# The handover from attention to the experts in another order: the last three attention slots and the first nine expert tiles

## What was changed

Nine things are altered.

- ScalarE's load of the GELU table stands behind the copies for tile 1, no longer inside slot 61.
- The last slot has its own buffers: its turned probabilities go to a score buffer, its head output to bank 5.
- The scatters of batch 2 begin at head 8 and not 9. Those of batch 3 stand ahead of all adds of tiles, not behind the first two.
- The rows of tiles 0 to 2 are loaded once the early table and the scatters are there. They go into space that batch 2's xT leaves, which is why xT_h and xT_l are one tile now. The last down weights come behind them.
- VectorE takes the last attention statistics and the residual ahead of the clamp of tile 0.
- The gate and up product of tile 2 goes to bank 5, and that of tile 3 is made in two halves with the turn of the last batch between them.
- The routing, the products and the weighing of tiles 2 to 8 stand in another order on all engines; the plan of the last table follows the gated product of tile 5.
- The ring y has 6 buffers and not 5.
- At the start, ScalarE normalises x ahead of the first split of weights, VectorE takes the first two rotations ahead of the first split of wo, and GpSimd the second sine product ahead of low_qk(3).

The diff at its core; the order of the last tiles on each engine is cut where it only goes on:

```diff
-XG, XT, AR, YR, SUMS, LATE = 9, 2, 3, 5, 3, 3
+XG, XT, AR, YR, SUMS, LATE = 9, 2, 3, 6, 3, 3
...
+        turned = [probT[:, :]] * (SLOTS - 1) + [score[:, 0, :]]
+        ps_oT = [bank[4]] * (SLOTS - 1) + [bank[5]]
-        ps_gu = bank[2:4]
+        ps_gu = [bank[2], bank[3], bank[5]] + [bank[2 + (i + 1) % 2] for i in range(3, TILE_MAX)]
... the loads
             sp.wait_ge(dma_scatter, 16 * (TILES - 2) * TOP)
+            sp.wait_ge(pe_v, (SLOTS - H) // 2)
+            for i in range(3):
+                load_rows(i)
             sp.wait_ge(pe_v, SLOTS // 2)
+            load_dn(H // 2 - 1)
+            load_dn(E - 1)
+            start_sum(2)
             sp.wait_ge(pool_sin, SLOTS)
             sp.wait_ge(dve_rope, SLOTS)
-            sp.wait_ge(pe_s, SLOTS)
-            for i in range(3):
-                load_rows(i)
-            load_dn(H // 2 - 1)
-            load_dn(E - 1)
... GpSimd
-                    if 9 <= h < 13:
-                        scatter(4, h - 9)
-                        scatter(5, h - 9)
+                    if 8 <= h < 12:
+                        scatter(4, h - 8)
+                        scatter(5, h - 8)
...
-            for i in range(2):
-                add_rows(i)
             may_scatter(B - 1)
             for t in (6, 7):
                 for k in range(TOP):
                     scatter(t, k)
-            for i in range(2, EARLY):
+            pool.wait_ge(dma_start, 16 * (B - 1))
+            for i in range(EARLY):
                 add_rows(i)
... ScalarE
-            for n in range(SLOTS):
+            for n in range(SLOTS - 3):
...
-                if n + 3 == SLOTS:
-                    load_table(ACT.Gelu_apprx_sigmoid, 0)
...
+            probT_out(SLOTS - 3)
+            softmax_exp(SLOTS - 1)
+            oT_high(SLOTS - 3)
+            values(SLOTS // 2 - 1)
+            probT_out(SLOTS - 2)
+            probT_out(SLOTS - 1)
+            oT_high(SLOTS - 2)
+            xgT_out(0)
+            oT_high(SLOTS - 1)
+            sc.wait_ge(dve_early_table, 1)
+            sc.wait_ge(dma_gu, 16 * E)
+            experts = {0: place_gu(0)}
             place_tile(1)
-            gelu(0)
+            load_table(ACT.Gelu_apprx_sigmoid, 0)
             place_tile(2)
             place_tile(3)
+            normalise("b", B - 1, xn, x)
+            gelu(0)
             gelu(1)
... VectorE
+            normalise_prob(SLOTS - 2)
+            early_table_out()
+            oT_low(SLOTS - 4)
+            row_max(SLOTS - 1)
+            normalise_prob(SLOTS - 1)
+            oT_low(SLOTS - 3)
             dve.wait_ge(dma_gu, 16 * E)
             experts = {0: place_gu(0)}
+            oT_low(SLOTS - 2)
+            experts[1] = place_gu(1)
             oT_low(SLOTS - 1)
-            experts[1] = place_gu(1)
-            clamp(0, experts[0])
             attn_stats(B - 1)
             experts[2] = place_gu(2)
+            residual(B - 1)
+            experts[3] = place_gu(3)
+            dve.wait_ge(pe_pT, SLOTS)
+            clamp(0, experts[0])
... further down
-            plan_tiles()
             clamp(5, experts[5])
             gated(5)
-            experts[7] = place_gu(7)
-            table_out()
+            plan_tiles()
+            experts[8] = place_gu(8)
             clamp(6, experts[6])
             gated(6)
-            experts[8] = place_gu(8)
+            table_out()
... TensorE
+            scores(SLOTS - 1)
+            turn_prob(SLOTS - 3)
+            v_half(SLOTS // 2 - 1, 1)
+            output_rows(SLOTS - 4)
+            weigh_values(SLOTS - 3)
+            turn_prob(SLOTS - 2)
+            output_rows(SLOTS - 3)
+            turn_prob(SLOTS - 1)
+            weigh_values(SLOTS - 2)
+            pe.wait_ge(dve_rope, SLOTS)
+            turn_tile(0)
+            weigh_values(SLOTS - 1)
+            output_rows(SLOTS - 2)
             turn_tile(1)
+            output_rows(SLOTS - 1)
             gate_up(0)
-            output_rows(SLOTS - 1)
             turn_tile(2)
             gate_up(1)
             turn_tile(3)
             gate_up(2)
-            gate_up(3)
+            gate_up(3, [0])
+            turn_moe(B - 1)
+            gate_up(3, [1])
+            router_logits(B - 1)
+            turn_tile(4)
```

More of the change, by code:

```diff
@@ L122, in block_kernel @@
         scopes.append(ExitStack())
-        xT_h = part("xT_h", [P, 2, KM, T], F32R)
-        xT_l = part("xT_l", [P, 2, KM, T], F32R)
+        xT_parts = part("xT_parts", [P, 2, 2, KM, T], F32R)
+        xT_h, xT_l = xT_parts[:, :, 0, :, :], xT_parts[:, :, 1, :, :]
         rope_cos = part("rope_cos", [P, T])
@@ L189, in block_kernel @@
         ps_qk = bank[0:2]
-        ps_s, ps_pT, ps_oT, ps_v = bank[2:6]
+        ps_s, ps_pT = bank[2:4]
+        ps_v = bank[5]
+        ps_oT = [bank[4]] * (SLOTS - 1) + [bank[5]]
         ps_r = bank[6:8]
@@ L202, in block_kernel @@
         ps_x = bank[0:2]
-        ps_gu = bank[2:4]
+        ps_gu = [bank[2], bank[3], bank[5]] + [bank[2 + (i + 1) % 2] for i in range(3, TILE_MAX)]
         ps_y = bank[4:6]
-        ps_out = [ps_y[i % 2] for i in range(TILE_MAX - 1)] + [ps_gu[TILE_MAX % 2]]
+        ps_out = [ps_y[i % 2] for i in range(TILE_MAX - 1)] + [ps_gu[TILE_MAX - 2]]
         ps_sum = bank[6:8] + bank[0:2]
@@ L443, in _ @@
                 load_gu(E // 2 + j)
[L444 to L449, removed]
+                if j:
+                    sp.wait_ge(pe_v, (SLOTS - H) // 2 + j)
+                    load_dn(j - 1)
+                    load_dn(E // 2 + j - 1)
             def load_rows(i):
@@ L568, in _ @@
             times_sine(0)
+            times_sine(1)
             low_qk(3)
-            times_sine(1)
             low_v(1)
@@ L689, in oT_high @@
                     sc.wait_ge(pe_r, n - 1)
-                copy(oT_h[:, n % 2, :], ps_oT[:, 0:T]).then_inc(act_oT, 1)
+                copy(oT_h[:, n % 2, :], ps_oT[n][:, 0:T]).then_inc(act_oT, 1)
             def probT_out(n):
                 sc.wait_ge(pe_pT, n + 1)
-                copy(probT[:, :], ps_pT[:, 0:P + T]).then_inc(act_pT, 1)
+                copy(turned[n], ps_pT[:, 0:P + T]).then_inc(act_pT, 1)
             def normalise(kind, u, out, src, each_tile=None):
@@ L787, in _ @@
             sc.dma_start(mask[:, :], mask_d).then_inc(dma_mask, 16)
+            normalise("x", 0, xn, x)
             high_qk(0)
-            normalise("x", 0, xn, x)
-            high_qk(1)
             sc.wait_ge(pe_xT, 1)
             copy(xT_h[:, 0, :, :], ps_s[:, :].rearrange("p (k t) -> p k t", k=KM)).then_inc(act_xT, 1)
+            high_qk(1)
             high_v(0)
@@ L850, in place_tile @@
                 xgT_out(i)
+            probT_out(SLOTS - 3)
[10 more added lines that the diff above has]
+            experts = {0: place_gu(0)}
             place_tile(1)
-            gelu(0)
+            load_table(ACT.Gelu_apprx_sigmoid, 0)
             place_tile(2)
             place_tile(3)
+            normalise("b", B - 1, xn, x)
+            gelu(0)
             gelu(1)
-            normalise("b", B - 1, xn, x)
+            moeT_out(B - 1)
+            experts[4] = place_gu(4)
             gelu(2)
-            moeT_out(B - 1)
+            load_table(ACT.Exp, 1)
+            expo_out(B - 1)
+            xgT_out(4)
+            experts[5] = place_gu(5)
             weigh(0, experts[0])
+            load_table(ACT.Gelu_apprx_sigmoid, 2)
+            xgT_out(5)
+            gelu(3)
             weigh(1, experts[1])
[L862 to L866, removed]
+            experts[6] = place_gu(6)
             weigh(2, experts[2])
-            place_tile(5)
             gelu(4)
+            xgT_out(6)
+            routeT_out(B - 1)
+            experts[7] = place_gu(7)
+            gelu(5)
             weigh(3, experts[3])
-            place_tile(6)
-            routeT_out(B - 1)
-            gelu(5)
+            xgT_out(7)
+            experts[8] = place_gu(8)
             weigh(4, experts[4])
-            place_tile(7)
+            xgT_out(8)
             gelu(6)
-            place_tile(8)
             weigh(5, experts[5])
@@ L881, in _ @@
             weigh(6, experts[6])
+            sc.wait_ge(dve_table, 1)
+            experts[EARLY] = place_gu(EARLY)
+            weigh(7, experts[7])
             gelu(8)
-            weigh(7, experts[7])
-            sc.wait_ge(dve_table, 1)
-            place_tile(EARLY)
+            xgT_out(EARLY)
             for i in range(EARLY, TILE_MAX + 2):
@@ L981, in oT_low @@
                 dve.wait_ge(act_oT, n + 1)
-                dve.tensor_tensor(oT_l[:, n % 2, :], ps_oT[:, 0:T], oT_h[:, n % 2, :].bitcast(F32),
+                dve.tensor_tensor(oT_l[:, n % 2, :], ps_oT[n][:, 0:T], oT_h[:, n % 2, :].bitcast(F32),
                                   ALU.subtract).then_inc(dve_oT, 1)
@@ L1148, in clamp @@
                 for r in range(2):
-                    m = dve.tensor_scalar(gate[:, i % 2, r, :], ps_gu[i % 2][:, r * P:(r + 1) * P],
```

(90 more changed lines are left out.)

3 lines of the change are left out of this document (1 added, 2 removed).

## The program it belongs to

```python
# x: (4, 256, 256); 16 heads of 128; 16 experts of 256 hidden features, 4 chosen per token
def attention(x):
    q, k, v = x @ wq, x @ wk, x @ wv                 # per head
    q, k = rope(q), rope(k)
    p = softmax(q @ k.T / 128 + causal_mask)
    return (p @ v) @ wo                              # summed over the heads
def experts(x):
    logits = x @ router_weight.T + router_bias
    top_val, top_idx = top_k(logits, 4); score = softmax(top_val)
    gate, up = split(x @ gate_up_proj[e] + gate_up_bias[e])
    gate, up = minimum(gate, 7), clip(up, -7, 7)
    out[e] = ((up + 1) * gate * sigmoid(1.702 * gate)) @ down_proj[e] + down_bias[e]
    return sum over the 4 chosen e of score[e] * out[e]
x = x + layernorm(attention(layernorm(x)))
x = x + layernorm(experts(layernorm(x)))
```

## Where the time went without the edit

| | us |
|---|---|
| median of 3 runs (504.24 to 505.99) | 505.46 |
| profiled execution | 505.74 |
| its span | 503.9 |
| TensorE busy in the span | 473.7 (94%) |
| VectorE busy | 362.8 (72%) |
| ScalarE busy | 325.8 (65%) |
| GpSimd busy | 241.0 (48%) |

### Profiler output for the unedited kernel

One profiled execution on the slowest core, in us unless ns is written; L12 is line 12 of the kernel. 1 busy time (PEld: TensorE's weight loads), 2 busy tenths in 40 slices (PEclk: granted clock), 3 DMA queues, 4 the chain that ended last, 5 costly groups with the idle time before them and its releaser, 6 DMA issues. The chain is left out here.

```text
span 503.9 us, 11715 instructions
## 1 busy us (share of the span) xinstructions
PE 473.7 (94%) x3482; PEld 442.8 (88%) x3482; DVE 362.8 (72%) x1267; ACT 325.8 (65%) x815; POOL 241.0 (48%) x228
## 2 busy tenths in 40 slices
PE   6699999999999999999999999799689999999994
PEld 4699899999999999999999997688479999999993
DVE  4798798787876687876687797277357678776665
ACT  4778987768585767586777657447156756655612
POOL 2888784444222355535443335015634555655512
PEclk9999999999999999999999999799789999999998
DMA  8367651999400000000365466532454655656662
GB/s 245 110 192 233 220 186 53 373 368 370 164 1 1 23 25 36 23 26 36 130 220 180 126 177 192 183 89 57 92 136 70 110 91 100 104 92 102 148 188 85
DMA packets 63885, 67.49 MB, mean 134 GB/s; under 512 B 5008, under 2 KB 58704, under 8 KB 63824
## 3 DMA queue, kind: packets, MB, share of 16 engines
q1 hardware_dynamic: 55232, 55.66, 35.5%
q0 software_dynamic: 7872, 10.49, 11.8%
q10 hardware_dynamic: 720, 0.59, 0.4%
HBM read 32.63 MB, written 34.10 MB: 132 GB/s over the span
## 5 line engine op out<-in xcount | busy, mean ns | idle before, releaser
L529 POOL TENSOR_TENSOR by_sin<-by_sin,rope_sin 128x512 f32<-128x512 f32 x64 | 82.8, 1294 | 143.2 <-ACT by_sin L653 143.2
L1538 PE MATMUL bank<-xgT,gu_now 128*128 128x128 f32 x752 | 95.3, 280 | 4.4 <-DVE gu_now L1139 2.1
L627 POOL DMA_INDIRECT sum_d<-y,xg x44 | 70.3, 1598 | 60.7 <-ACT y L781 55.8
L653 ACT ACTIVATE by_sin<-bank 64x512 f32<-64x512 f32 x128 | 75.7, 591 | 33.4 <-PE bank L1340 31.7
L1538 PEld LDWEIGHTS bank<-xgT,gu_now 128*128 128x128 f32 x752 | 90.5, 196 | 6.1 <-issue 3.4
L1340 PE MATMUL bank<-xT_h,qk_h 128*128 128x256 f32 x256 | 77.6, 303 | 4.3 <-DVE qkT L957 1.7
L675 ACT ACTIVATE prob<-score,row_bias 128x128 f32<-128x128 f32 (+1 forms) x128 | 57.0, 447 | 29.6 <-DVE row_bias L967 26.1
L1340 PE MATMUL bank<-xT_h,qk_l 128*128 128x256 f32 x256 | 72.5, 283 | 0.0
L1340 PE MATMUL bank<-xT_l,qk_h 128*128 128x256 f32 x256 | 72.4, 283 | 0.0
L967 DVE CUSTOM_DVE_ANT_0 score<-bank,mask 128x128 f32<-128x128 f32 (+1 forms) x128 | 40.3, 351 | 22.3 <-issue 22.2
L957 DVE TENSOR_TENSOR qkT<-bank,by_sin 128x512 f32<-128x512 f32 x64 | 44.2, 691 | 16.7 <-POOL by_sin L529 14.0
(11 more groups left out here) (183 smaller groups left out, 1183.5 us busy)
## 6 DMA issues: line engine op xcount, KB each, us to landing
rows_d<-blank SPq DMA_DIRECT2D x32, 576.0 KB, 7.5
gu_w<-_L_ffn_gate_up_proj_dram SPq DMA_DIRECT2D x16, 512.0 KB
xg<-rows_d SPq DMA_DIRECT2D x47, 144.0 KB
dn_w<-in_L_ffn_down_proj_dram SPq DMA_DIRECT2D x16, 256.0 KB
sum_d<-blank SPq DMA_DIRECT2D x2, 1152.0 KB, 9.8
raw_qk<-in_L_attn_wq_dram SPq DMA_DIRECT2D x16, 128.0 KB, 3.6
raw_qk<-in_L_attn_wk_dram SPq DMA_DIRECT2D x16, 128.0 KB, 3.7
raw_v<-in_L_attn_wv_dram SPq DMA_DIRECT2D x8, 256.0 KB, 2.8
```

Of the source, the lines that this page charges most:

```text
L529: pool.tensor_tensor(v, v, rope_sin[:, :].unsqueeze(1).broadcast_to([P, 2, T]), ALU.mult).then_inc(pool_sin, 1)
L627: pool.indirect_dma_start(out=sum_d[HOME[i]], out_offset=bass.IndirectOffsetOnAxis(ap=xg[:, i % XG, TOKEN:TOKEN + 1].bitcast(U32), axis=0) ...
L653: return sc.activation(out, in_, ACT.Copy)
L1538: m = pe.matmul(ps_gu[i % 2][:, (2 * s + r) * P:(2 * s + r + 1) * P], gu_now[:, i % 2, k, s, r * P:(r + 1) * P], xgT[:, i % XT, k, :], sta ...
```

## On the chip

Run time went down by 0.98%.

The changed kernel takes 500.03 us (median of 6 runs, 498.94 to 500.71) against 505.73 us for the kernel before beside it; the ratio is 0.9902, with a 95% interval of 0.9873 to 0.9931. The profiled execution took 498.94 us, its span is 497.0 us and its mean granted clock 0.984. One of the six runs of the kernel before took 2658.1 us; without it the median is 505.46 us. A ratio can differ by a tenth or two of a per cent from the quotient of the medians beside it.

A forecast was written before the change was run, and what follows sets the result against it. TensorE was taken to bound the kernel on both sides of the changed stretch. About 5.3 us won in the handover less 0.8 us new waiting gave 4.5 us: 505.46 becomes 501.0 us, range 497.0 to 505.3.

The forecast's parts named there:

- The size of the handover: From attention to the experts: 2.85 us wait plus half-clock work, about 5.3 us, less 0.8 us new waiting, 4.5 us gained.
- the half clock: TensorE behind the slot 61 wait: some 5 us of work at clock 0.50 would take 2.5 us at full clock.
- new waits: First tile's rows must land before its turn, and last slots' copies queue on ScalarE: 0.8 us taken off.
- the first hole: At slot 61: GELU table load of 1.28 us precedes the oT_h copy; TensorE's 2.85 us wait should mostly go.
- The start: The small moves in the prologue, counted as nothing.
- The second hole: Around the last table: VectorE's 8.16 us without an instruction, then clock 0.50; should return much the same, counted as nothing.
- The way to the other side: Last eight scatters precede adds: 8.16 us pause doubles, first hole shrinks only 1.28 us; about 509 us; slower chance 0.13.

## Looking back

### Why the prediction was right in size and only half right in its cause

The prediction was 501.0 us with a range of 497.0 to 505.3; measured 500.03. The main cause of the gain is the handover from attention to the experts. TensorE no longer stops there and no longer falls to half clock. Its wait at slot 61 went from 2.85 to 0.60 us, the granted clock of the stretch from 326 to 328 us from 0.50 to 1.00, and the first gate and up product starts 4.9 us sooner, counted from a common point early in batch 1 (ScalarE's first copy of the sums' starting values). The gain of 7.0 us between the two profiled executions has three parts: 1.4 us up to that point, 4.9 us in the handover, 0.7 us in everything behind it.

**The size of the handover: right, in part by errors that cancel.** The prediction counted 2.85 us for the wait and 2.5 us for the half clock, some 5.3 us, and took off 0.8 us for new waits: 4.5 us. The traces have 4.9 us, or 5.5 us up to where the first gate and up product and the last slot's output rows are both done, as the new kernel takes them in the other order. The wait gave back 2.25 us, less than was counted. The half clock of the old kernel lasted from 322.84 to about 328.9 us, by the clocks of its 2 us windows; at full clock those 6.1 us of work would be about 3.0, so the estimate of its cost is 3.0 us, more than was counted. And the new waits didn't come: from 316 to 322 us TensorE idles 0.67 us in all, 0.60 of it the wait at slot 61, and tile 0 is turned at 319.99 us without a wait. That the sum lay so near is partly luck.

**What opens the first hole: half right.** The prediction put the hole down to the table load: "ScalarE loads the GELU table for 1.28 us ... and only then copies oT_h; TensorE waits 2.85 us". This step failed in part. The load, the last thing ahead of the wait, was about half of it. With the load alone moved in the old kernel the wait fell to 1.32 us and the clock stayed at 1.00, but TensorE then idled 2.2 of the 4 us from 322 to 326 us for lack of the rows of tile 0, which were asked for only at 323.10 us. The handover got 2.0 us shorter instead of 4.9, and the kernel took 503.15 us, 0.5% less than before where the whole change gives 1.0%. With the load put back into slot 61 of the new kernel, TensorE waited 1.38 us, kept its full clock and lost 1.1 us in the handover, and the kernel took 499.79 us (ratio to before 0.9908, the change itself 0.9902).

By the Trainium skill, page "ScalarE: Activation LUTs", section "What ACT_TABLE_LOAD costs", a switch of tables costs 1.283 us for the load and about 1.38 us of drain, 2.66 us in all. The trace of the new kernel with the load put back agrees with the first figure and not with the sum: the load starts at 317.67 us, the next copy at 319.08 us, 1.41 us in all with a use of the table of 0.20 us between them.

**What the wait is made of.** In the kernel before, two chains reach TensorE close together, so taking one away uncovers the other.

- The chain of the slots: ScalarE pauses 2.44 us at slot 60 while the last scatters of batch 2 run, then come the table load and the wait, and then half clock. With these scatters put back to their old slots in the new kernel the pause came back at 2.38 us. In one execution with both scatters and table load put back, the wait was 1.87 us, the clock fell to 0.59 and 0.56, and the handover lost 3.6 us of its 4.9; but that execution was the slowest of six (504.06 us, median 501.55).
- The chain of the rows: tile 0 can't be loaded before the scatters have landed. The old kernel asks for the rows at 322.57 us, after SyncE has waited 4.2 us for the scatters, the new one at 315.72 us. With the start, the table load and the scatters made new in the old kernel, and nothing else, the rows were still asked for at 322.09 us; TensorE then stood 2.80 us for them, the handover got 2.6 us shorter, and the kernel gained only 0.4% (502.81 us).

**How far the cause is settled.** No part put back alone in the new kernel lost the gain. Ratios to the kernel before were 0.9880 with late scatters (501.41 us), 0.9881 with late scatters and the table load (501.55 us), 0.9866 with late row loads (500.61 us), 0.9871 with shared buffers for the last slot (500.80 us). All lie clear of 1, but their intervals reach up to 0.9955, so each may have lost 2 to 3 us of the gain. The traces give each part alone 1.1 us or less of the handover. The rest hangs on the parts together or on what those kernels kept: the new order of the last slots and first tiles, and the order of the last expert weights, 1.5 MB issued from 307.13 to 309.71 us where the old kernel with three parts has 310.06 to 311.96 us. The weight order is the likelier. From the last scatter's issue to the first row load it takes 3.7 to 4.8 us in six traces with the new weight order and 7.1 to 9.7 us in four with the old, and the 2.6 us that the three parts gained in the handover and the 2.80 us spent on the rows add up to 5.4 us, the size of the gain. This is argued from traces; neither the weight order nor the order of the slots and tiles was run by itself.

**The half clock: right for the two kernels, but no fixed price.** TensorE's clock fell to 0.50 behind the wait of 2.85 us and stays at 1.00 in the new kernel. Between them the length of one wait doesn't decide: waits of 1.32 and 1.38 us left the clock at 1.00, one of 1.87 us was followed by 0.59, and the 2.80 us in which the old kernel with the three parts stood for tile 0's rows left it at 1.00. Nor does the wait set how long the half clock lasts: with only the start changed, a wait of 2.86 us was followed by about 3 us of it, not 6.1. The Trainium skill, page "TensorE: Matmul & The Clock Gate", section "What's actually happening", has the same two levels, 1.2 GHz after idleness and 2.4 GHz when busy; the rows agree with the levels.

**The start: counted as nothing, and not settled.** The common point came 1.4 us sooner in the new kernel and 1.1 us sooner with the start alone changed (503.74 us, ratio 0.9988, interval 0.9950 to 1.0026), which the timed runs don't part from nothing. In seven other kernels with the new start it stood at 164.1 to 165.3 us, against 165.4 and 165.6 us in two with the old one, so part of the 1.4 us is scatter between executions.

**The second hole: right in time.** The prediction said that the pause around the last table would come back in much the same size. The slots of the last batch were known 9.95 us sooner (336.81 against 346.76 us), 3.7 us more than the 6.3 us by which the first gate and up product moved. But the stretch from the first gate and up product to the first statistics took 159.8 us against 160.5. What was won in the routing was given back in the pause: VectorE's longest stop is shorter, 4.92 us instead of 8.16, but now ScalarE, VectorE and TensorE all stand still for 4.9 to 5.4 us until 354 us. Without the last eight scatters the new kernel took 489.07 us, 11.0 us less (10.4 us by the ratios), and TensorE was busy 14.7 us of the 15 from 340 to 355, at full clock, where the new kernel has 7.6. That is what those scatters cost with all that waits for them, and the change left it alone.

**The way to the other side**, a pause grown by another 8 us, didn't happen. Its own terms don't give the 509 us that stand there either: 505.46 plus 8.16 less 1.28 is 512.3 us.

### What to carry to other kernels

The instruction ahead of a wait need not be its cause. Where two chains arrive together, moving one part alone shows only the distance to the second, and putting one part back can show next to nothing; look up when the other input was issued before a wait is priced. Where something waits for scattered rows, try issuing the bulk weight loads well ahead of the scatters; the traces here speak for it, but no run tried it by itself. And measure a pause by leaving out the suspected transfers before three engines are reordered around it.

### What the runs showed of the hardware

Eight indirect scatters from GpSimd, issued back to back every 1.3 us, go with long stops of the other engines. In the kernel after, ScalarE, VectorE and TensorE stood idle for 5.26, 4.92 and 5.42 us at once until 354 us, and the profile names no instruction that released them ("remote" or "issue"). GpSimd had issued the last scatter at 347.15 us and was busy with adds by then, 4.08 us of the 5 from 350 us, but without the scatters the same adds stopped nobody and the kernel took 489.07 instead of 500.03 us. What passes between the scatters and the engines, whether instructions or semaphores are held up, no row shows.

The packets of a scatter can lie behind a plain load: with 1.5 MB of weights issued at 310 to 312 us in the old kernel with the three parts, 53 of its packets moved only after 316 us, though GpSimd had issued the last at 312.40 us.

The kernel before varied from one series of runs to the next (medians of 504.08, 504.91 and 506.53 us), and that is as much as most of the parts are worth.
